# Reordering gates, ups and one tanh in two expert stages of a vision tower

### What is the reference?

```python
# stage one (8 experts, hidden 256, top 1 with a capacity)
hmid = relu(einsum('ecd,edf->ecf', buf, w1) + b1[:, None, :])
ybuf = einsum('ecf,efd->ecd', hmid, w2) + b2[:, None, :]
y_tok = ybuf[idx, pos_g] * (prb * kept)[:, None]
# stage three (8 experts, hidden 128, top 2 of a softmax)
for e in range(E):
    h = gelu(einsum('bsd,dh->bsh', xn, W1[e]) + b1[e])
    y_e = einsum('bsh,hd->bsd', h, W2[e]) + b2[e]
    y = y + y_e * w_full[..., e, None]
```

### Which lines change?

In stage one the transposes come after four ups instead of six; one up stands between them and the wait for the transposed gates, and three behind the first gate. The last two gates go into ZA and ZB, ahead of the last six downs. In stage three two ups stand behind the first gate, and the gates are put into other banks in another order. ScalarE does the tanh that the gates need behind the second chunk instead of the first.

```diff
-        GATE_AT = {0: [G] * 2 * E, 1: [G, ZA, ZB, G], 2: [G, G, ZA, ZB, G, ZA, ZB, G]}
+        GATE_AT = {0: [G] * (2 * E - 4) + [ZA] * 2 + [ZB] * 2, 1: [G, ZA, ZB, G], 2: [G, ZA, G, ZB, ZA, G, ZB, ZA]}
...
-                early = {0: (2, 6), 1: (4, 4), 2: (6, 6)}[n]
+                early = {0: (2, 4), 1: (4, 4), 2: (6, 6)}[n]
...
-                if n == 2:
-                    up(6)
+                if n == 0:
+                    up(4)
                 pe.wait_ge(S["comb_t"], n + 1)
                 pe.wait_ge(S["sels"], 16)
 
                 if n == 0:
-                    for pair in range(E):
-                        gate(pair, G, 2 * pair - 1 if pair > 0 else None)
-                        if pair == 0:
-                            bias2(True)
-                        else:
-                            down(2 * pair - 2)
-                            down(2 * pair - 1)
+                    gate(0, G)
+                    up(5)
+                    bias2(True)
+                    up(6)
+                    up(7)
+                    for pair in range(1, E - 2):
+                        gate(pair, G, 2 * pair - 1)
+                        down(2 * pair - 2)
+                        down(2 * pair - 1)
                         for ch in (2 * pair + 6, 2 * pair + 7):
                             if ch < chunks:
                                 up(ch)
-                    down(chunks - 2)
-                    down(chunks - 1)
+                    pe.wait_ge(S["act_out"], chunks - 1)
+                    gate(E - 2, ZA)
+                    pe.wait_ge(S["act_out"], chunks)
+                    gate(E - 1, ZB)
+                    for ch in range(chunks - 6, chunks):
+                        down(ch)
...
                 else:
                     gate(0, G)
+                    up(6)
                     up(7)
-                    gate(1, G, 0)
                     pe.wait_ge(S["act_out"], BASE[2] + 7)
-                    gate(2, ZA)
+                    gate(1, ZA)
+                    gate(2, G, 0)
                     bias2(True)
                     pe.wait_ge(S["act_out"], BASE[2] + 8)
                     gate(3, ZB)
-                    gate(4, G, 1)
                     down(0)
                     down(1)
-                    gate(5, ZA, 2)
-                    gate(6, ZB, 3)
-                    mm(psY, c("ident"), HP[:, :], start=False, stop=False, skip_group_check=True)
+                    gate(4, ZA, 1)
+                    gate(5, G, 2)
                     down(2)
                     down(3)
-                    gate(7, G, 4)
+                    gate(6, ZB, 3)
+                    gate(7, ZA, 4)
+                    mm(psY, c("ident"), HP[:, :], start=False, stop=False, skip_group_check=True)
                     for ch in range(4, chunks):
                         down(ch)
...
-            hidden(2, ACT.Gelu, range(1))
+            hidden(2, ACT.Gelu, range(2))
             act.wait_ge(S["exp_in"], 3)
             act.activation(m6[2][0:TT, :], m6[1][0:TT, :], ACT.Tanh, scale=0.5).then_inc(S["exp_out"], 1)
-            hidden(2, ACT.Gelu, range(1, E))
+            hidden(2, ACT.Gelu, range(2, E))
```

### What did one profiled run look like?

The page is one execution under the profiler, slowest core; times in us unless marked ns, Lnnn a source line. Parts: engine busy times, 40 slices in busy tenths (PEclk is TensorE's granted clock), DMA queues, the critical chain, the costliest instruction groups (busy, mean ns, idle before and its releaser), DMA issues.

```text
span 167.5 us, 2891 instructions
## 1 busy us (share of the span) xinstructions
PE 148.9 (89%) x1122; PEld 72.0 (43%) x1122; DVE 102.5 (61%) x284; ACT 71.7 (43%) x133; POOL 32.3 (19%) x83
## 2 busy tenths in 40 slices
PE   6999889989997997988998896999799998999970
PEld 2446265534542352534543312466335454564420
DVE  7314876844657629487497799932868466213981
ACT  3736942756362010365430000615574056476523
POOL 7400000037778400001000000700039200000000
PEclk9999999999999999999999996999999999999999
DMA  5999960000000000000032000000000000000001
GB/s 171 328 429 319 301 244 0 4 0 2 2 6 0 0 0 0 0 4 0 0 56 54 0 0 2 0 4 0 0 4 0 0 0 4 0 0 4 2 0 35
DMA packets 4916, 8.26 MB, mean 49 GB/s; under 512 B 2747, under 2 KB 2875, under 8 KB 4774
## 3 DMA queue, kind: packets, MB, share of 16 engines
q1 hardware_dynamic: 4902, 8.07, 14.9%
HBM read 7.70 MB, written 0.37 MB: 48 GB/s over the span
## 4 chain that ended last, share of the span: by engine, by line
PE 60%; DVE 23%; ACT 8%; DMA 4%; issue 3%; POOL 0%; DVEq 0%; ACTq 0%; POOLq 0%
PE ps L386 9%; PE ps L445 8%; PE ps L432 7%; DVE scores L1280 5%; PE ps L793 5%; PE ps L439 4%; PE ps L393 3%; PE ps L400 3%; DMA k_scratch<-k_parts_tok 2%; DVE scores_rest L1299 2%; PE ps L536 2%; PE ps L544 2%; ACT hidden L855 2%; DMA k_parts_img<-k_scratch 2%; DVE hidden_gated L1090 1%
## 5 line engine op out<-in xcount | busy, mean ns | idle before, releaser
L386 PE MATMUL ps<-idle_operand 128*128 128x512 bf16 x153 | 42.8, 403 | 4.1 <-DVE scores L1280 1.7
L1090 DVE TENSOR_TENSOR hidden_gated<-hidden,ps 128x576 f32<-128x576 f32 x28 | 19.9, 751 | 10.3 <-PE ps L439 8.9
L855 ACT ACTIVATE hidden<-ps,weights_sb 128x576 f32<-128x576 f32 x28 | 19.5, 737 | 12.0 <-PE ps L432 9.5
L386 PEld LDWEIGHTS ps<-idle_operand 128*128 128x128 bf16 x153 | 13.5, 104 | 22.2 <-issue 6.2
L847 ACT ACT_TABLE_LOAD x16 | 20.5, 1283 | 0.3
L835 ACT ACTIVATE squares<-ps 128x288 f32<-128x288 f32 x8 | 3.3, 411 | 33.9 <-PE ps L445 9.2
L445 PE MATMUL ps<-hidden_gated,weights_sb 128*64 128x288 f32 x112 | 16.4, 419 | 0.0
L1029 DVE COPY centred<-ps 128x288 f32<-128x288 f32 x8 | 3.7, 457 | 17.2 <-ACT squares L835 17.2
L432 PE MATMUL ps<-h,weights_sb 64*128 64x288 f32 x80 | 13.0, 436 | 1.1 <-ACT hidden L855 0.8
L300 POOL CAST combine_parts_T<-combine_parts_T 48x288 f32<-48x288 bf16 x3 | 1.3, 421 | 65.2 <-DVE combine_parts_T L1061 65.2
L1280 DVE TENSOR_REDUCE scores<-ps 128x32 f32<-128x512 f32 (+1 forms) x15 | 8.8, 665 | 2.2 <-PE ps L679 2.2
(11 more groups left out here) (284 smaller groups left out, 231.9 us busy)
## 6 DMA issues: line engine op xcount, KB each, us to landing
patch_sb<-patches SPq DMA_DIRECT2D x6, 288.0 KB, 5.4
weights_sb<-weights SPq DMA_DIRECT2D x1, 1108.0 KB, 9.5
weights_sb<-weights SPq DMA_DIRECT2D x1, 717.0 KB, 14.5
weights_sb<-weights SPq DMA_DIRECT2D x1, 689.0 KB, 13.2
weights_sb<-weights SPq DMA_DIRECT2D x1, 640.0 KB, 7.2
weights_sb<-weights SPq DMA_DIRECT2D x1, 512.0 KB, 11.9
weights_sb<-weights SPq DMA_DIRECT2D x1, 394.0 KB, 12.9
weights_sb<-weights SPq DMA_DIRECT2D x1, 375.5 KB, 6.5
```

The lines of the kernel that those rows point to most:

```text
L386: mm(PS[:, bank, :], idle_in[:, 0:P], idle_in[:, :], start=True, stop=True)
L855: act.activation(HR[:, at % RING, :, :], two(ZA if ch % 2 == 0 else ZB), func, bias=w(f"b1_{n}")[:, ch:ch + 1]).then_inc(S["act_out"], 1)
L1090: dve.tensor_tensor(HG[:, at % GRING, :, :], HR[:, at % RING, :, :], two(GATE_AT[n][ch]), ALU.mult)\
```

### What were the times without the change?

| | before |
|---|---|
| time, median of 3 runs | 168.89 us (168.25 to 169.76) |
| profiled execution, its own time | 169.38 us |
| its span | 167.5 us |
| TensorE busy | 148.9 us (89%) |
| VectorE busy | 102.5 us (61%) |
| ScalarE busy | 71.7 us (43%) |
| granted TensorE clock, mean | 0.988 |
| chain that ended last | TensorE 60%, VectorE 23%, ScalarE 8% |
| busy in stage one's middle, 36.0 to 53.5 us | TensorE 16.39, VectorE 9.93, ScalarE 8.49 |
| busy in stage three's end, 126.0 to 136.0 us | TensorE 10.00, VectorE 5.88, ScalarE 3.64 |

### What did the forecast say?

TensorE was taken to set the pace, its waits at both ends of stage one being winnable: 1.0 + 1.0 + 0.3 = 2.3 us, with small stalls 168.89 - 2.4 = about 166.5 us; 8 chances in 10 for 165.3 to 167.6.

### Faster or slower?

New time over old: 0.9882, so faster.

| | after |
|---|---|
| time, median of 6 runs | 167.17 us (166.77 to 167.7); before, over 6 runs: 169.06 us |
| ratio on record | 0.9882, 95% interval 0.986 to 0.9905 (the two medians alone give 0.9888) |
| span of the profiled execution | 165.8 us |

The kernel became 1.9 us faster (169.06 - 167.17). From the page of the kernel after: busy time by engine and, in the later line, the chain that ended last.

What follows compares the result with a forecast made beforehand.

Steps and rivals of the forecast that it cites:

- Stage three: Stage three: with tanh and second chunk exchanged, ups come 0.6 us earlier, the dense stretch only about 0.3 us earlier.
- small stalls: Around the three places of the change: perhaps a little more gain, taking the 2.3 us sum to 2.4 us.
- The front of stage one: Front of stage one: transposes start at about 33.85 instead of 35.28, second gate at about 37.4 instead of 38.39; 1.0 us.
- The end of stage one: End of stage one: last two gates lose their 0.49 us waits, six downs find VectorE ahead; 1.0 us more.
- The way to a slower time: Steady pairs: out of phase, four pairs each wait 0.8 us for ScalarE or VectorE, 3.2 us in all; about 169.7 us.

### Why the forecast of a gain was right, and where its sum was off

The main cause of the gain is waiting that is gone at both ends of stage one: TensorE's at the front, and at the end VectorE's, which stood idle while the next gate waited for the one gate bank. The matmuls are the same before and after; from the stage's first up to VectorE's read of the sum it took 25.09 us before and 23.10 after, 1.99 us less. Stage three brought 0.32 us, and 0.45 us were lost right behind stage one. 1.99 + 0.32 - 0.45 = 1.86 us, where the medians differ by 1.9 (169.06 to 167.17 us; the ratio lies between 0.986 and 0.9905). The two profiled executions are only 1.7 us apart in span, mainly because in the second one the first up stands 0.14 us later (30.72 and 30.86). The granted TensorE clock was full, 1.00, in both stages of both kernels, so the clock does not explain the gain. From the squares to stage three's first up it was 0.97 on average before and 1.00 after, and that stretch still took 59.13 and 59.18 us.

All three parts were run alone, and the trace gave each its own share. The squares are ScalarE's first operation behind a stage, on the way to the next one:

| from the traces, us | stage one, first up to read of the sum | guard, read to squares | stage three, first up to squares | ratio of the times |
|---|---|---|---|---|
| before | 25.09 | 3.10 | 15.24 | |
| whole change | 23.10 | 3.55 | 14.92 | 0.9882 |
| front of stage one alone | 24.36 | 3.09 | 15.24 | 0.9967 |
| end of stage one alone | 23.82 | 4.04 | 15.24 | 0.999 |
| stage three alone | 25.09 | 3.09 | 14.92 | 0.9975 |
| whole change, GpSimd's second copy later | 23.09 | 3.09 | 14.92 | 0.9849 |

Without the guard the three shares make 2.31 us, where the forecast had 2.3 (2.4 with an allowance for small stalls). That they agree so well is luck in part: one term was too large and the next too small by the same amount.

**The front of stage one: mechanism right, 1.0 us forecast, 0.73 measured.** The forecast moved the transposes up and added what TensorE does from there to the second gate. The transposes did stand behind ups that did not matter yet, and they now start 0.06 us after VectorE's split (33.73 + 0.20 to 33.99). The term was too large because the pieces up to the second gate were priced too low: an up between other work holds TensorE 0.68 us (34.23 to 34.91) and not 0.6, and the gate and the bias together 0.35 + 0.68 us, not 0.85. A look at TensorE's waits would have told as much: up to the second gate it does the same eight ups, gate and bias before and after, so little more than its idle time could be won, and the two waits that the trace before shows there add up to 0.60 us. Both are gone.

```profile
30.72 1.24 PE L432 MATMUL ps<-h,weights_sb 64*128 64x288 f32 x8
...
33.96 1.39 PE L432 MATMUL ps<-h,weights_sb 64*128 64x288 f32 x8 [0.21 <-ACT hidden L855]
...
35.98 0.42 PE L439 MATMUL ps<-combine_parts_T,selectors 128*128 128x288 bf16 x2 [0.39 <-DVE combine_parts_T L1061]
```

**The end of stage one: right about the gates, not about the downs; 1.0 us forecast, 1.27 measured.** The forecast counted TensorE's two idle times of 0.49 us in front of the last two gates, and took it that the six downs behind them find VectorE ahead. The two waits are gone, but the last down follows VectorE's last multiplication, before and after. Before:

```profile
51.55 1.42 DVE L1090 TENSOR_TENSOR hidden_gated<-hidden,ps 128x576 f32<-128x576 f32 x2 [0.61 <-PE ps L439]
53.58 1.42 DVE L1090 TENSOR_TENSOR hidden_gated<-hidden,ps 128x576 f32<-128x576 f32 x2 [0.61 <-PE ps L439]
55.05 0.20 PEld L445 LDWEIGHTS ps<-hidden_gated,weights_sb 128*64 128x64 f32 x4 [0.47 <-DVE hidden_gated L1090]
```

After:

```profile
48.93 4.22 DVE L1097 TENSOR_TENSOR hidden_gated<-hidden,ps 128x576 f32<-128x576 f32 x6 [1.22 <-PE ps L439]
53.20 0.20 PEld L445 LDWEIGHTS ps<-hidden_gated,weights_sb 128*64 128x64 f32 x4 [0.47 <-DVE hidden_gated L1097]
```

The last down's weights (PEld is TensorE's weight load) come 0.05 us after the last multiplication has ended, at 55.05 behind 55.00 and at 53.20 behind 53.15. So VectorE sets this end, and what was won is its two idle times of 0.61 us, 1.22 of the 1.27 us: with both gates out ahead of the six downs its last six multiplications run as one row of 4.22 us.

**Stage three: 0.3 us forecast, 0.32 measured, the size in part by luck.** The forecast had the dense stretch of gates and downs start 0.3 us earlier, held back by ScalarE's seventh chunk. The first gate came 0.76 us earlier after the first up (5.52 us instead of 6.28). But two ups now stand behind it instead of one (0.48 us more), and the next gate, which needs a bank that ScalarE must have emptied, waits 0.36 us where the gate there waited 0.26. So the dense stretch started only 0.18 us earlier, 7.47 us after the first up (124.16 - 116.69) instead of 7.65 (125.69 - 118.04). The other 0.14 us came inside the stretch: before, one of its rows of four gate matmuls took 0.80 us (126.67), where every such row takes 0.66 now. That this row is where the 0.14 us went is read from the trace and was not tested alone.

**What the sum left out: 0.45 us, lost again behind stage one in the guard.** The guard is what VectorE does with the sum: it reads it out of PSUM, makes three comparisons in SBUF and replaces what is not finite. The forecast put only TensorE, ScalarE and VectorE into the sum and took the rest of the kernel as simply earlier. GpSimd runs its own chain of small operations beside stage one and ends with two copies of constants from SBUF to SBUF. Before, the second one ended at 56.45 us, 0.15 us after the guard's first comparison had started, and cost next to nothing. Now the guard comes 1.85 us earlier and GpSimd's copy only 1.40 (55.73 to 54.33), so that the comparison (54.45) starts just behind the copy and takes 0.76 us instead of 0.32. Moving that one copy behind the guard brought the comparison back to 0.31 us and the guard to 3.09 us. The change then took 0.9849 of the time before, near the 0.986 of the forecast (166.5 of 168.89 us); its interval, 0.9823 to 0.9875, overlaps that of the change alone, so the rows show the collision and the times do not contradict it.

The Trainium skill has a rule for this on the page "SBUF — State Buffer", in "Who interferes with whom": a VectorE `tensor_scalar` can enter a mode that uses a second pair of ports, shared with GpSimd, and whoever starts first keeps the other out for the whole instruction. The traces agree in time, though they do not show the ports: the three comparisons that were held up ended 0.16 or 0.17 us after the copy did (54.45 + 0.76 against 54.33 + 0.72 with the whole change), and VectorE's read out of PSUM took 0.46 us whether or not a copy ran beside it.

**The parts do not add up, and that is the same cause.** With the end of stage one changed alone, 1.27 us were gained there and 0.94 of it lost in the guard: GpSimd's chain stood where it was before, and both copies fell on comparisons. With the front changed alone nothing was lost, since that also starts GpSimd's chain earlier (its first step in this stage waits for the transposed gates). Together the two bring 1.54 us up to the squares (1.99 - 0.45), alone 0.74 and 0.33.

**The way to a slower time did not come up.** It was that the new order puts the steady pairs of chunks out of phase, so that each of four waits 0.8 us for ScalarE or VectorE. The pairs kept their distance of 2.64 us (gates at 37.80, 40.45, 43.09), with no TensorE wait in them.

### What carries over to other kernels?

When waits are taken out of a stage, list what runs on the engines that are off the chain around the new end, GpSimd's copies above all, and see which VectorE operations they will now stand beside. Put the last gates of a stage, or whatever shares one buffer there, into buffers that the finished producer leaves free, so that the engine that consumes them runs without a gap, and look which engine the last instruction of the stage really follows. A part that measures as nothing alone (here a ratio of 0.999) can have gained 1.27 us in its stage and lost it right behind, so look at the stage in the trace before dropping it.

### What did the hardware show that was not expected?

The VectorE comparisons that were held up by GpSimd's copy show no idle time in the profile. The wait lies in their own duration: 0.76, 0.69 and 0.86 us where the same operations take 0.29 to 0.32, and each ends 0.16 or 0.17 us after the copy. VectorE's read out of PSUM beside a running copy kept its 0.46 us. GpSimd's copies kept their 2.10 and 0.72 us in every run.
